# A second layer dealt out anew over the engines: TensorE one step ahead, two normalisations moved to ScalarE, the filler matmuls taken out of the steps, and the last wait moved to SyncE

## The chip, the cores and the metric

The kernel runs on one core of a Trainium2 chip. The core has a matmul engine (TensorE, PE in the profile; PEld is its weight load), a vector engine (VectorE, DVE), an activation engine (ScalarE, ACT), a general engine (GpSimd, POOL) and SyncE (SP), which here only issues transfers. Each engine takes its instructions in the order in which they are written and they meet by semaphores. The metric is the device time of one execution, in microseconds (us), lower is better.

## What is computed

Three layers over a residual of 1024 tokens (16 sequences of 64) of 512 features. The first is a cross attention over 512 context rows per sequence. The second, which the change rewrites, works on the normalised residual:

```python
V = x
K = jnp.exp(_linear(x, Wk1, bk1))
K_cum = jnp.cumsum(K, axis=1) + 1e-06
S = jnp.cumsum(K * V, axis=1) / K_cum
Q = jax.nn.sigmoid(_linear(x, Wq1, bq1))
O_ar = S * Q
E = jnp.concatenate([zero, V[:, 1:, :] - O_ar[:, :-1, :]], axis=1)
qk2_in = jnp.concatenate([zero, x[:, :-1, :]], axis=1)
K2 = _ma_k_activation(_linear(qk2_in, Wk2, bk2))
S2 = jnp.cumsum(K2 * E, axis=1)
...
return _linear(O_ar + O_ma, Wproj, bproj)
```

The third normalises again, picks 2 of 8 experts for each token by a router, and adds the experts' gated products to the residual.

## The kernel before, in words

float32 products are made of three matmuls on pairs of high and low parts (`split_matmul`), so every operand has a `_hi` made by ScalarE and a `_lo` made by VectorE (or GpSimd).

The second layer goes over the 1024 tokens in four steps of 256 tokens (two tiles of 128 rows); `g` is the step. The features are split in two units, `u`, of 256 features each. One step needs: the two normalised tiles (`xn2`), turned by TensorE (`turned2`), copied out as `x2T`, `x2T_hi`, `x2T_lo`; for each unit three products (`unit_products`: keys, queries, second keys; 24 matmuls of 256 columns each); ScalarE's exp and tanh of them; then on VectorE a chain of dependent operations, whose semaphore `links` counts them: the running sum of keys (`key_sum`), the 1e-6 added to it, its reciprocal (`key_inv`), the running sum of key times value (`value_sum`; the product `key_value` is GpSimd's), the quotient (`state`), `o_ar2`, `err`, `key_err`, a running sum `err_sum`, `o_ma2`, `mixed_out`. ScalarE rounds that to `o_hi`, VectorE takes the rest as `o_lo` (`mixed_rest`). With both units there, TensorE makes the projection (`second_output`, 24 matmuls of 512 columns), VectorE adds it to the residual and normalises a third time (`third_stats`, `third_means`, `third_normed`), with a power taken by GpSimd (`third_norm`); TensorE turns the result (`normed_turned`), ScalarE copies it out (`x3T`) and TensorE makes the router's logits (`router_logits`), 8 columns wide.

Steps 1 and 2 are one hardware loop, steps 0 and 3 stand outside it. The order on each engine is written by hand in its function `step`. TensorE makes step `g`'s first products, the projection of step `g-1`, step `g`'s second products, and the logits of step `g-1`. Where TensorE waits it is given small matmuls by an identity (`keep_warm`), whose results nobody reads. The bias of the projection is added to the residual by GpSimd ahead of the projection (L497). GpSimd also copies the third normalised rows aside (L487), and SyncE stores them from there.

Behind the layer stand the routing, a chain of small operations, and the experts, for which SyncE streams weights. At the end GpSimd scatters each tile's result into the output by an indirect transfer and waits for the last of them.

Of the kernel before, what the change touches and what calls it, by code (L numbers as in the profile page):

```python
# [5 lines left out]
P = 128  # L6
# [24 lines left out]
LINKS = 11  # L31
# [17 lines left out]
def program(nc, x, ctxT, mask, wq, bq, wk, wv, bv, wf, bf, wq1, bq1, wk1, bk1, wk2, bk2, wproj, bproj, router,  # L49
# [5 lines left out]
    with ExitStack() as stack:  # L55
# [21 lines left out]
        meanvar2, rstd2 = sb("meanvar2", [P, NT, 2], F32), sb("rstd2", [P, NT], F32)  # L77
        stats3, meanvar3, rstd3 = sb("stats3", [P, 2, 6], F32), sb("meanvar3", [P, 2, 2], F32), sb("rstd3", [P, 2], F32)
# [50 lines left out]
        with ExitStack() as b_scope:  # L129
            def sbb(name, shape, dt):  # L130
# [8 lines left out]
            x2T_hi, x2T_lo = sbb("x2T_hi", [P, C, STEP], F32R), sbb("x2T_lo", [P, C, STEP], F32R)  # L139
            xn2 = sbb("xn2", [P, 2, D], F32)  # L140
            unit = [P, 2 * STEP]
            key_exp, query_tanh, key2_tanh, key_value, mixed_out = (
                [sbb(f"{n}{u}", unit, F32) for u in range(2)]
                for n in ("key_exp", "query_tanh", "key2_tanh", "key_value", "mixed_out"))
            key_sum, key_inv, value_sum, state, o_ar2, err, key_err, err_sum, o_ma2 = (
                sbb(n, unit, F32) for n in ("key_sum", "key_inv", "value_sum", "state", "o_ar2", "err", "key_err", "err_sum",
                                            "o_ma2"))
            o_hi, o_lo = sbb("o_hi", [P, C, STEP], F32R), sbb("o_lo", [P, C, STEP], F32R)
            carry, bproj_row = sbb("carry", unit, F32), sbb("bproj_row", [P, D], F32)
            xn3_now, x3T = sbb("xn3_now", [P, 2, D], F32), sbb("x3T", [P, 2, D], F32)  # L150
# [25 lines left out]
            turn2 = [keys1[0], queries1[0]]  # L176
            swap = [placed(b_scope, "psum", f"swap{n}", [P, 512], F32) for n in range(2)]

        with ExitStack() as c_scope:
# [31 lines left out]
            "l2_hi", "l2_lo", "wp_split", "xn3_stored", "bproj_in", "tables_made", "order_made"))  # L211
        bn2, mv2, rstd2_step, rstd2_done, xn2_done = (sem(n) for n in ("bn2", "mv2", "rstd2_step", "rstd2_done", "xn2_done"))
        bn3, mv3, rstd3_step, rstd3_done, xn3_done, xn3_kept = (
            sem(n) for n in ("bn3", "mv3", "rstd3_step", "rstd3_done", "xn3_done", "xn3_kept"))
        t2_mm, t2_hi, t2_lo, l2_mm, l2_act, kv_done, links, o_hi_done, o_lo_done = (
            sem(n) for n in ("t2_mm", "t2_hi", "t2_lo", "l2_mm", "l2_act", "kv_done", "links", "o_hi_done", "o_lo_done"))
        bproj_added, wp_mm, l2_done, col_scaled = (sem(n) for n in ("bproj_added", "wp_mm", "l2_done", "col_scaled"))
# [39 lines left out]

        def steps(engine, step):

            step(0)  # L260
            with engine.Fori(1, STEPS - 1) as g:
                step(g)
            step(STEPS - 1)
# [42 lines left out]
        def _(sp):  # L306
# [34 lines left out]
            for n in range(4):  # L341
                if n >= 2:
                    sp.wait_ge(l2_lo, n - 1)
                sp.dma_start(l2_raw[n % 2][:, :, :], weights[n].rearrange("p (c n) -> p c n", c=C)).then_inc(l2_in[n], 16)
                if n == 1:
                    sp.wait_ge(o_done, NT)
                    sp.dma_start(bproj_row[:, :], bproj.partition_broadcast(P)).then_inc(bproj_in, 16)
# [8 lines left out]
            def normed_row(i):  # L356
                sp.wait_ge(xn3_kept, i + 1)
# [21 lines left out]
            with sp.Fori(1, EXPERTS) as e:  # L379
                for n in range(4):  # L380
                    sp.wait_ge(piece_lo[n], e * PIECE_PARTS[n])
                    piece(e, n)

        @block.gpsimd
        def _(pool):
# [7 lines left out]
            nc.gpsimd.memset(eps_tile[:, :], EPS).then_inc(zeros_made, 1)  # L393
            pool.wait_ge(zeros_made, 7)
# [38 lines left out]
            def second_norm(n, tiles):  # L433
                pool.wait_ge(mv2, tiles.stop)
                nc.gpsimd.tensor_scalar(rstd2[:, tiles], meanvar2[:, tiles, 1], EPS, None, ALU.add).then_inc(rstd2_step, 1)
# [32 lines left out]
            def third_norm(g):  # L468
                pool.wait_ge(mv3, g * 2 + 2)
                nc.gpsimd.tensor_tensor(rstd3[:, :], meanvar3[:, :, 1], eps_tile[:, :], ALU.add).then_inc(rstd3_step, 1)  # L470
# [3 lines left out]
            def key_times_value(g, u):  # L474
                n = g * 2 + u
                pool.wait_ge(l2_act, n * 3 + 1)
                if not at_start(g):
                    pool.wait_ge(links, (n - 1) * LINKS)
# [1198 lines left out]
```

## Time and profile before

| what | value |
|---|---|
| three runs, median | 1148.2 us (1146.28 to 1150.23) |
| the profiled execution | 1151.95 us; span 1150.2 us |
| TensorE busy | 1099.7 us, 96% |
| VectorE busy | 889.8 us, 77% |
| ScalarE busy | 590.2 us, 51% |
| GpSimd busy | 214.9 us, 19% |
| second layer, first `key_sum` to last logits | 629.84 to 774.25 us of the span |

The span is the time from the first to the last instruction of the profiled execution; a busy TensorE counts the filler matmuls too. A stage is a stretch of the span between two marks; here the marks are the starts of `key_sum` of unit 0 in each step, the end of the last `mixed_out` and the end of the last logits.

### The profile page before, as it was taken

To read this page: it belongs to the slowest core of one execution; us is meant where nothing else is said; L and a number is where in the kernel's file an instruction comes from. 1 tells how busy PE (TensorE), PEld (TensorE's weight loads), DVE (VectorE), ACT (ScalarE), POOL (GpSimd) and SP (SyncE) were. 2 spreads that over 40 slices of the span, in tenths; PEclk is the share of its full clock that TensorE was granted. 3 is DMA by queue.
4 is the path that set the end of the run, shared out by engine and by line. 5 is a ranking of instruction groups with operands and counts; after the bars stand their busy time and mean duration, and the time that the engine had idled before them with its cause. 6 is when DMAs were issued, how large, how long until landed. Compare 5 with 4: busy or idle time off the path is not lost.

```text
span 1150.2 us, 18952 instructions
## 1 busy us (share of the span) xinstructions
PE 1099.7 (96%) x5862; PEld 938.8 (82%) x5863; DVE 889.8 (77%) x1703; ACT 590.2 (51%) x1092; POOL 214.9 (19%) x200
## 2 busy tenths in 40 slices
PE   5999999999999999999989899988999999999995
PEld 4788888888888888888868889978788888888884
DVE  6599899998989989899887998968367666466461
ACT  3677667677766667666644322232154534344330
POOL 2411100111101111001103223122123233132231
PEclk9999999999999999999998979988999999999998
DMA  6211011110111110111012200073355656366211
GB/s 229 92 47 38 10 46 46 46 46 3 43 46 46 46 45 2 44 46 46 1 68 89 74 1 0 1 292 136 126 187 171 230 179 211 96 216 203 70 32 17
DMA packets 20245, 96.73 MB, mean 84 GB/s; under 512 B 4256, under 2 KB 4272, under 8 KB 13040
## 3 DMA queue, kind: packets, MB, share of 16 engines
q1 hardware_dynamic: 15152, 86.54, 21.0%
q0 software_dynamic: 5056, 9.72, 4.4%
q8 instruction: 20, 0.33, 0.1%
q14 instruction: 17, 0.14, 0.0%
HBM read 87.85 MB, written 9.18 MB: 84 GB/s over the span
## 4 chain that ended last, share of the span: by engine, by line
PE 80%; DVE 11%; ACT 3%; issue 3%; DMA 1%; DVEq 0%; POOL 0%; ACTq 0%; SPq 0%; POOLq 0%
PE proj L1302 11%; PE proj L1303 10%; PE proj L1304 10%; PE turn L1419 3%; PE gate L1302 3%; PE up L1304 3%; PE gate L1303 3%; PE up L1302 3%; PE gate L1304 3%; PE up L1303 3%; PE y_ps L1303 3%; PE y_ps L1304 3%; PE y_ps L1302 3%; PE mix L1363 3%; PE score L1409 2%
## 5 line engine op out<-in xcount | busy, mean ns | idle before, releaser
L831 DVE TENSOR_TENSOR w_lo<-w_raw,w_hi 128x2048 fp32r<-128x2048 f32 x48 | 108.4, 2290 | 46.1 <-ACT w_hi L765 26.5
L414 POOL TENSOR_TENSOR qbd_lo<-qT,qbd_hi 32x256 fp32r<-32x256 f32 x64 | 47.8, 747 | 477.1 <-PE score L1410 454.3
L672 ACT ACTIVATE keys<-proj 64x512 fp32r<-64x512 f32 x128 | 75.9, 593 | 103.5 <-PE proj L1304 101.8
L765 ACT ACTIVATE w_hi<-w_raw 128x2048 fp32r<-128x2048 f32 x48 | 90.1, 1910 | 51.3 <-PE y_ps L1304 32.4
L800 ACT ACTIVATE gate_tanh<-gate 128x512 f32<-128x512 f32 x38 | 22.7, 598 | 162.0 <-PE up L1304 162.0
L1302 PE MATMUL proj<-ctx_hi,wk_hi 128*128 128x512 f32 x256 | 101.8, 397 | 1.9 <-issue 0.8
L1302 PE MATMUL proj<-wv_hi,ctx_hi 128*128 128x512 f32 x256 | 103.0, 402 | 0.0
L1303 PE MATMUL proj<-wv_lo,ctx_hi 128*128 128x512 f32 x256 | 100.5, 393 | 0.0
L1304 PE MATMUL proj<-wv_hi,ctx_lo 128*128 128x512 f32 x256 | 100.3, 392 | 0.0
L1303 PE MATMUL proj<-ctx_lo,wk_hi 128*128 128x512 f32 x256 | 100.1, 391 | 0.0
L1304 PE MATMUL proj<-ctx_hi,wk_lo 128*128 128x512 f32 x256 | 100.0, 391 | 0.0
L929 DVE CUSTOM_DVE_ANT_0 soft<-score,mask_add 128x512 f32<-128x512 f32 x128 | 86.0, 688 | 18.0 <-issue 14.2
L677 ACT ACTIVATE soft<-soft,neg_max 128x512 f32<-128x512 f32 x128 | 92.2, 724 | 13.3 <-DVE neg_max L929 12.2
L831 DVE TENSOR_TENSOR keys<-proj,keys 64x512 fp32r<-64x512 f32 x128 | 88.1, 688 | 11.5 <-ACT keys L672 8.6
L681 ACT ACTIVATE pt_both<-turn 128x512 fp32r<-128x512 f32 x128 | 72.8, 596 | 37.4 <-PE turn L1419 37.0
L831 DVE TENSOR_TENSOR pt_both<-turn,pt_both 128x512 fp32r<-128x512 f32 x128 | 86.3, 684 | 3.0 <-ACT pt_both L681 2.0
L528 POOL DMA_INDIRECT out<-y_sb,added_to x19 | 45.0, 2370 | 229.8 <-DVE y_sb L1254 229.8
L1241 DVE SCALAR_TENSOR_TENSOR silu<-gate_tanh,gate 128x512 f32<-128x512 f32 x38 | 26.1, 688 | 72.3 <-ACT gate_tanh L800 72.1
L1363 PE MATMUL mix<-pt_both,v_both 128*128 128x256 f32 x512 | 73.6, 290 | 2.2 <-DVE aT L964 2.2
L941 DVE TENSOR_SCALAR soft<-soft,row_inv 128x512 f32<-128x512 f32 x128 | 70.0, 547 | 4.5
L1363 PEld LDWEIGHTS mix<-pt_both,v_both 128*128 128x128 f32 x512 | 66.9, 191 | 7.6 <-DVE aT L964 2.4
L1419 PE MATMUL turn<-ident,soft 128*128 128x128 f32 x512 | 69.7, 275 | 0.0
(263 smaller groups left out, 2857.3 us busy)
## 6 DMA issues: line engine op xcount, KB each, us to landing
w_raw<-in_gate_up SPq DMA_DIRECT2D x16, 2048.0 KB, 8.0
ctx_raw<-in_ctxT SPq DMA_DIRECT2D x16, 1024.0 KB, 4.8
w_raw<-in_down SPq DMA_DIRECT2D x16, 1024.0 KB, 6.4
mask_raw<-in_mask SPq DMA_DIRECT2D x32, 128.0 KB, 2.5
l_raw<-in_wk SPq DMA_DIRECT2D x2, 1024.0 KB, 6.0
normed_rows<-xn SPq DMA_DIRECT2D x8, 256.0 KB, 9.0
out<-resid SPq DMA_DIRECT2D x8, 256.0 KB, 9.1
resid<-in_x SPq DMA_DIRECT2D x2, 512.0 KB, 3.7
```

The source lines that it names most:

```text
L672: nc.scalar.activation(keys[own, j, half, :], proj[u % 2][own, :], ACT.Copy).then_inc(kv_hi, 1)
L677: nc.scalar.activation(probs[:, j % 4, :], scores[:, j % 2, :], ACT.Exp, bias=neg_max[:, j:j + 1], scale=-1.0, accum_out=row_sum[:, j:j + ...
L681: nc.scalar.activation(pt_both[:, 0, j, :, :], turn[j % 2][:, :].rearrange("p (c n) -> p c n", c=C), ACT.Copy).then_inc(pt_hi_done, 1)
L765: nc.scalar.activation(hi, raw, ACT.Copy).then_inc(piece_hi[n], 1)
L831: return nc.vector.tensor_tensor(out_lo, whole, hi.bitcast(F32), ALU.subtract)
L929: nc.vector.tensor_tensor_reduce(out=scores[:, j % 2, :], in0=score[j % 2][:, :], in1=mask_add[:, :], scale=-SCALE, scalar=3e38, op0=ALU.a ...
L941: nc.vector.tensor_scalar(probs[:, j % 4, :], probs[:, j % 4, :], row_inv[:, j:j + 1], None, ALU.mult).then_inc(p_done, 1)
L1302: pe.matmul(out_, l_hi, r_hi, start=first, stop=False)
L1303: pe.matmul(out_, l_hi, r_lo, start=False, stop=False)
L1304: return pe.matmul(out_, l_lo, r_hi, start=False, stop=last)
L1363: last = pe.matmul(mix[k % 2][:, 256 * n:256 * n + 256], v_both[:, kt, m, :, :].rearrange("p l n -> p (l n)"), pt_both[:, :, m, kt, :], st ...
L1419: last = pe.transpose(turn[j % 2][:, P * kt:P * kt + P], probs[:, j % 4, P * kt:P * kt + P], ident[:, :])
```

## The change

All four steps are written out. TensorE makes the products of step `g+1` during step `g`, and turns `x2T` of step `g+2`; `x2T_hi` and `x2T_lo` have two buffers. `keep_warm` goes out of `unit_product` (but for the very first), `second_output`, and `normed_turned` of steps 0 and 1. The second and the third normalisation go from VectorE (one operation per tile) to ScalarE (two dependent operations per tile, an add of the negated mean and a product); ScalarE also adds the 1e-6 (`key_sum_eps`). The bias of the projection becomes two matmuls of one row each per tile (`bproj_rows`), split in high and low parts. GpSimd loses the bias addition and the copy of normalised rows, and gains the negated means. `key_value` and `mixed_out` have one buffer in place of two, and `value_sum` shares one with `err_sum`. The wait for the last scatter goes from GpSimd's end to SyncE's.

```diff
-            pool.wait_ge(last_landed, 16)
...
+            sp.wait_ge(last_landed, 16)
...
+            def second_normed(g, t):
...
+                nc.scalar.activation(xn2[:, t, :], resid[:, i, :], ACT.Identity, bias=minus_mean2[:, i:i + 1]).then_inc(xn2_centred, 1)
+                act.wait_ge(xn2_centred, i + 1)
+                nc.scalar.activation(xn2[:, t, :], xn2[:, t, :], ACT.Copy, scale=rstd2[:, i:i + 1]).then_inc(xn2_done, 1)
...
+            for g in range(STEPS):
+                if g:
+                    key_sum_eps(g, 0)
+                    if g >= 2:
+                        normed_turned(g - 2)
+                        router_logits(g - 2)
+                for k in range(3):
+                    gate(g, 1, k)
+                if g == 0:
+                    l2_weight(3, wp_hi)
...
+                mixed_high(g, 0)
+                if g < STEPS - 1:
+                    gate(g + 1, 0, 0)
+                    gate(g + 1, 0, 1)
...
+                key_sum_eps(g, 1)
+                if g < STEPS - 1:
+                    gate(g + 1, 0, 2)
...
+                if g:
+                    for t in range(2):
+                        third_normed(g - 1, t)
...
+            for g in range(STEPS):
+                key_scan(g, 0)
+                if g:
+                    mixed_rest(g - 1, 1)
...
+                chain_middle(g, 0)
+                chain_back(g, 0)
+                if g:
+                    second_output(g - 1)
...
+                key_scan(g, 1)
+                mixed_rest(g, 0)
+                chain_middle(g, 1)
+                if g < STEPS - 2:
                     for t in range(2):
-                        turned2(g + 1, t)
...
+                        turned2(g + 2, t)
+                chain_back(g, 1)
...
             def second_output(g):
                 pe.wait_ge(wp_split, 1)
-                if not at_start(g):
...
+                pe.wait_ge(o_lo_done, g * 2 + 2)
+                if g:
                     pe.wait_ge(lg_out, g * 2)
-                for link in (7, 8, 9, 10, 11):
-                    pe.wait_ge(links, (g * 2 + 1) * LINKS + link)
-                    keep_warm(swap[0], 3 if link < 11 else 4)
-                pe.wait_ge(o_lo_done, g * 2 + 2)
                 for t in range(2):
+                    bproj_rows(t)
...
+            for g in range(STEPS):
+                if g:
+                    second_output(g - 1)
+                if g < STEPS - 1:
+                    unit_products(g + 1, 0)
+                if g < STEPS - 2:
+                    for t in range(2):
+                        turned2(g + 2, t)
+                if g < STEPS - 1:
+                    unit_products(g + 1, 1)
+                if g:
+                    normed_turned(g - 1)
+                    router_logits(g - 1)
```

The second half of a step on VectorE, last step, before:

```order
L1026 SCALAR_TENSOR_TENSOR key_sum<-carry,key_exp 128x512
L1028 TENSOR_SCALAR key_sum<-key_sum 128x512
L1030 RECIPROCAL key_inv<-key_sum 128x512
L1092 TENSOR_SCALAR xn_now<-resid,meanvar,rstd 128x512 x2
L1036 SCALAR_TENSOR_TENSOR value_sum<-carry,key_value 128x512
L1038 TENSOR_TENSOR state<-value_sum,key_inv 128x512
```

The same place in step 1 of the changed kernel, on VectorE:

```order
L1056 SCALAR_TENSOR_TENSOR key_sum<-carry,key_exp 128x512
L1097 SCALAR_TENSOR_TENSOR o_lo<-mixed_out,o_hi 128x512
L1062 SCALAR_TENSOR_TENSOR value_sum<-carry,key_value 128x512
L1064 RECIPROCAL key_inv<-key_sum 128x512
L1066 TENSOR_TENSOR state<-value_sum,key_inv 128x512
L875 TENSOR_TENSOR x2T_lo<-x2T,x2T_hi 128x4x128 x2
```

The addition of 1e-6 and `xn_now` are gone, and `o_lo` and the running sum of values stand between the sum of keys and its reciprocal.

ScalarE in step 0, before (`wp_hi` is the high part of the projection's weights, for which GpSimd then makes `wp_lo`):

```order
L704 ACTIVATE x2T<-queries 128x4x128
L727 ACTIVATE o_hi<-mixed_out 128x512
L697 ACTIVATE wp_hi<-l_raw 128x2048
```

The same place in the changed kernel, ScalarE in step 0:

```order
L731 ACTIVATE key_exp<-keys,bk_col 128x256 x2
L731 ACTIVATE query_tanh<-queries,bq_col 128x256 x2
L731 ACTIVATE key_tanh<-keys,bk_col 128x256 x2
L685 ACTIVATE wp_hi<-l_raw 128x2048
L740 ACTIVATE o_hi<-mixed_out 128x512
L731 ACTIVATE key_exp<-keys,bk_col 128x256 x2
L731 ACTIVATE query_tanh<-queries,bq_col 128x256 x2
L719 ACTIVATE key_sum<-key_sum,key_eps 128x512
```

`wp_hi` now stands ahead of `o_hi` of the first unit, and two activations on the next step's products stand ahead of the 1e-6 for the second unit.

TensorE around the router, in the loop before (the row above the first is the last of a unit's products, the row behind the last the first of the next unit's):

```order
L1304 MATMUL keys<-x2T_hi,wk_lo 128x256
L1309 MATMUL swap<-ident 128x128 x10
L1497 MATMUL swap<-ident,xn_now 128x128 x8
L1443 MATMUL keys<-ident,xn 128x128 x4
L1443 MATMUL queries<-ident,xn 128x128 x4
L1504 MATMUL swap<-router_sb,x3T 128x8 x8
L1309 MATMUL keys<-ident 128x128 x7
L1302 MATMUL keys<-x2T_hi,wk_hi 128x256
```

The same place in the changed kernel, from the last products of step 2 to the projection of step 1:

```order
L1314 MATMUL keys<-x2T_hi,wk_lo 128x256
L1517 MATMUL swap<-ident,xn 128x128 x8
L1524 MATMUL swap<-router_sb,x3T 128x8 x8
L1488 MATMUL swap<-bproj_hi,ones_r 128x512
L1489 MATMUL swap<-bproj_lo,ones_r 128x512
L1312 MATMUL swap<-wp_hi,o_hi 128x512
```

The small matmuls by the identity are gone, the projection follows the router, and it begins with the two bias rows.

## Rows read from the trace of the kernel before

**Rows 1.** Windows: stage, us, busy PE, PEld, DVE, ACT, POOL (count), PEclk, DMA.

```profile
629.84:658.60 28.76, 24.96 (x202) 23.94 (x200) 27.37 (x27) 9.12 (x18) 7.28 (x3) 1.00 0.20 74
658.60:694.31 35.71, 33.23 (x204) 31.74 (x205) 32.40 (x36) 9.22 (x22) 9.11 (x8) 0.81 0.00 1
694.31:730.78 36.47, 36.47 (x292) 35.49 (x291) 32.67 (x36) 9.48 (x23) 9.15 (x8) 1.00 0.00 0
730.78:759.90 29.12, 28.09 (x190) 25.78 (x189) 28.29 (x31) 6.01 (x15) 11.05 (x8) 0.92 0.32 113
759.90:774.25 14.35, 12.54 (x79) 10.61 (x77) 5.13 (x11) 5.67 (x7) 2.31 (x4) 0.93 0.77 302
```

**Rows 2.** Timeline of VectorE, last step: start, duration, operation.

```profile
730.78 1.23 DVE L1026 TENSOR_TENSOR_SCAN key_sum<-carry,key_exp 128x512 f32<-128x512 f32 x1
732.04 1.31 DVE L1028 TENSOR_SCALAR key_sum<-key_sum 128x512 f32<-128x512 f32 x1
...
743.40 1.28 DVE L1076 TENSOR_TENSOR resid<-swap,resid 128x512 f32<-128x512 f32 x2
...
746.04 0.69 DVE L1067 SCALAR_TENSOR_TENSOR o_lo<-mixed_out,o_hi 128x512 fp32r<-128x512 f32 x1
```

**Rows 3.** Groups of instructions, second layer: count, busy us, mean ns, idle before.

```profile
L1092 DVE TENSOR_SCALAR xn_now<-resid,meanvar,rstd 128x512 f32 (+1 forms) x8 | 5.8, 766 | 3.3 <-POOL rstd L472 3.3
...
L727 ACT ACTIVATE o_hi<-mixed_out 128x512 fp32r<-128x512 f32 x8 | 5.1, 631 | 62.0 <-DVE mixed_out L1062 53.8 <-PE swap L1304 8.3
```

**Rows 4.** Timeline of ScalarE, GpSimd and VectorE around `wp_lo`, and one `key_value`.

```profile
643.32 1.90 ACT L697 ACTIVATE wp_hi<-l_raw 128x2048 fp32r<-128x2048 f32 x1
...
645.30 4.74 POOL L503 TENSOR_TENSOR wp_lo<-l_raw,wp_hi 128x2048 fp32r<-128x2048 f32 x1 [9.93 <-ACT wp_hi L697]
...
648.86 2.25 DVE L1036 TENSOR_TENSOR_SCAN value_sum<-carry,key_value 128x512 f32<-128x512 f32 x1
...
749.00 1.26 POOL L479 TENSOR_TENSOR key_value<-key_exp,x2T 128x512 f32<-128x512 f32 x1
```

**Rows 5.** Timeline of TensorE: two products 24 matmuls apart, and two routers.

```profile
632.95 0.28 PE L1302 MATMUL queries<-x2T_hi,wq_hi 128*128 128x256 f32 x1
...
635.83 0.28 PE L1302 MATMUL keys<-x2T_hi,wk_hi 128*128 128x256 f32 x1
...
682.27 3.42 PE L1504 MATMUL swap<-router_sb,x3T 128*128 128x8 f32 x16
...
753.61 2.25 PE L1504 MATMUL swap<-router_sb,x3T 128*128 128x8 f32 x16 [0.23 <-ACT x3T L733]
```

**Rows 6.** Timeline of TensorE around two stretches at the lower clock.

```profile
584.41 0.39 PE L1304 MATMUL proj<-wv_hi,ctx_lo 128*128 128x512 f32 x1
587.58 0.52 PE L1409 MATMUL score<-keys,qbd_hi 128*128 128x512 f32 x1 [2.78 <-DVE neg_max L929]
...
591.29 0.39 PE L1302 MATMUL proj<-wv_hi,ctx_hi 128*128 128x512 f32 x1
...
757.15 0.63 PE L1304 MATMUL swap<-wp_hi,o_lo 128*128 128x512 f32 x1
757.58 0.63 PE L1302 MATMUL swap<-wp_hi,o_hi 128*128 128x512 f32 x1
```

**Rows 7.** Timeline of VectorE and TensorE at the last projection.

```profile
760.60 0.69 DVE L1067 SCALAR_TENSOR_TENSOR o_lo<-mixed_out,o_hi 128x512 fp32r<-128x512 f32 x1 [0.69 <-ACT o_hi L727]
...
763.59 0.48 PE L1302 MATMUL swap<-wp_hi,o_hi 128*128 128x512 f32 x1
...
766.20 0.39 PE L1304 MATMUL swap<-wp_hi,o_lo 128*128 128x512 f32 x1
```

**Rows 8.** Timeline of VectorE ahead of the first `key_sum`.

```profile
626.97 2.96 DVE L1006 TENSOR_SCALAR xn<-resid,meanvar,rstd 128x512 f32<-128x512 f32 x2
```

**Rows 9.** Timeline of GpSimd at the end; transfers: engine, count, us to landing.

```profile
1139.97 1.57 POOL L528 DMA_INDIRECT out<-y_sb,added_to  x1 [6.35 <-DVE y_sb L1254]
...
out<-y_sb,added_to POOLq DMA_INDIRECT x4, 4.8
```

More of the change, by code:

```diff
@@ L724, in mixed_high @@
                 act.wait_ge(links, n * LINKS + LINKS)
[L725 removed]
+                if u == 0 and g:
                     act.wait_ge(wp_mm, g * 2)
[L727 removed]
+                nc.scalar.activation(o_hi[:, 2 * u:2 * u + 2, :], mixed_out[:, :].rearrange("p (c n) -> p c n", c=2),
                                      ACT.Copy, scale=0.5).then_inc(o_hi_done, 1)
@@ new lines, in unit_product @@
+            def unit_product(g, u, k):
+                n = g * 2 + u
+                ps, hi, lo = ((keys1[u], wk1_hi, wk1_lo), (queries1[u], wq1_hi, wq1_lo), (keys2[u], wk2_hi, wk2_lo))[k]
+                if n == 0 and k == 0:
+                    pe.wait_ge(t2_hi, 2)
+                    keep_warm(keys2[0], 4)
+                    pe.wait_ge(t2_hi, 4)
+                    keep_warm(keys2[0], 3)
+                if k == 0:
+                    pe.wait_ge(t2_lo, g * 2 + 2)
+                    if g:
+                        pe.wait_ge(l2_act, (n - 1) * 3)
+                    if g >= 2 and u == 0:
+                        pe.wait_ge(t2_hi, g * 4 + 4)
+                if g == 0 and u == 0:
+                    pe.wait_ge(l2_hi, k + 1)
+                    keep_warm(ps, 5 if k else 2)
+                if g == 0:
+                    pe.wait_ge(l2_lo, k + 1)
+                for m in range(2):
+                    e = slice(P * (2 * u + m), P * (2 * u + m) + P)
+                    for c in range(C):
+                        last = split_matmul(ps[:, STEP * m:STEP * m + STEP], hi[:, c, e], lo[:, c, e],
+                                            x2T_hi[g % 2][:, c, :], x2T_lo[g % 2][:, c, :], c == 0, c == C - 1)
+                last.then_inc(l2_mm, 1)
@@ L1472, in second_output, with bproj_rows @@
+            def unit_products(g, u):
+                for k in range(3):
+                    unit_product(g, u, k)
+            def bproj_rows(t):
+                pe.wait_ge(bproj_split, 3)
+                pe.matmul(swap[t][:, :], ones_r[:, :], bproj_hi[:, :], start=True, stop=False)
+                pe.matmul(swap[t][:, :], ones_r[:, :], bproj_lo[:, :], start=False, stop=False)
             def second_output(g):
                 pe.wait_ge(wp_split, 1)
-                if not at_start(g):
+                pe.wait_ge(o_lo_done, g * 2 + 2)
+                if g:
@@ L1523, in _ @@
             pe.wait_ge(o_done, NT)
-            steps(pe, step)
+            unit_product(0, 0, 0)
+            for t in range(2):
+                turned2(1, t)
+            unit_product(0, 0, 1)
+            unit_product(0, 0, 2)
+            unit_products(0, 1)
+            for g in range(STEPS):
+                if g:
+                    second_output(g - 1)
+                if g < STEPS - 1:
+                    unit_products(g + 1, 0)
+                if g < STEPS - 2:
+                    for t in range(2):
+                        turned2(g + 2, t)
+                if g < STEPS - 1:
+                    unit_products(g + 1, 1)
+                if g:
+                    normed_turned(g - 1)
+                    router_logits(g - 1)
             pe.wait_ge(lg_out, NT - 2)
```

325 lines of the change are left out of this document (134 added, 191 removed).

## The prediction

> **What bounds the kernel now.** I began with the windows by stage, to see which engine is full in the layer that the change rewrites [rows 1]. From the first `key_sum` to the end of the last logits the layer takes 144.4 us. VectorE is busy 27.37 of 28.76 us in step 0, 32.40 of 35.71 in step 1, 32.67 of 36.47 in step 2 and 28.29 of 29.12 in step 3. TensorE looks as full, but its time holds the filler matmuls. What it must do in a step is less: 24 matmuls of a product take 2.88 us (632.95 to 635.83) [rows 5], so six take 17.3; the projection's 24 at 0.237 us (763.59 to 766.20 is eleven starts) [rows 7] take 5.7; a router takes 2.25 at the full clock [rows 5]; with some 2 us for transposes (estimate) that is about 27 us of 36. So the steps are VectorE's, and a change pays there by what it takes off VectorE or by which wait it ends. I then read VectorE's order of time for the price of one unit of the chain [rows 2].
>
> **Price of a unit.** From `key_sum` at 730.78 to the addition at 743.40 the chain takes 12.62 us with nothing else in it. The 1e-6 at 732.04 takes 1.31, with its gap 1.35; it leaves VectorE. `o_lo` at 0.69 comes between. That makes 12.0 us a unit, 24.0 a step. The two additions and two statistics take 2.64 (743.40 to 746.04) [rows 2]; with the two means, 2.8. Two `x2T_lo`, of `o_lo`'s kind and price, 1.3.
>
> **Step 1** then takes 24.0 + 2.8 + 1.3 = 28.1 us against 35.71, **-7.6**. What covers the moved work: ScalarE is busy 9.22 us in that step [rows 1] and gets at most ten operations of the price of `o_hi`, 0.63 [rows 3], so about 16 of 28. Where the 1e-6 comes back from ScalarE, VectorE meanwhile does `o_lo` and `value_sum`, about 1.9 us against 0.63. GpSimd's `key_value` (1.26 alone) [rows 4] can begin when `value_sum` of the unit before has ended, which is when VectorE enters the reciprocal, an operation of one operand.
>
> **Step 2** has no `x2T_lo`: 26.8 us of VectorE. Here TensorE comes late. After the turn of step 0 it has nothing: the router waits for ScalarE's copy `x3T`, which stands behind the 1e-6 of the new step. Counted from the step's start: `key_sum` 1.25, 1e-6 0.63, copy 0.63, router 2.25, logits 0.2, so the projection starts at 5.0. It has 28 matmuls with the four bias rows, 6.6 us; two products 5.8; tanh about 0.8; then the 1e-6 of the second unit, 0.6: 18.8. VectorE wants that at 12.0 + 2.8 + 1.25 + 0.69 + 1.2 = 17.9, so it waits 0.9 even at the full clock.
>
> Does the clock hold? At 584.41 the last matmul of a dense run starts, at 587.58 TensorE goes on after 2.78 us of idle time, and it is at full rate again from 591.29, 3.7 us later [rows 6]. At 757.15 to 757.58 the pitch is 0.43, the lower of the two levels (1.2 GHz), and full rate shows at 763.59 [rows 7], at most 6.4 us later. Step 1 of before stood at a granted clock of 0.81 [rows 1] with filler. The changed kernel leaves a gap of over 3 us ahead of the router, without filler, so I take a fall there. The router then takes 3.42 in place of 2.25 [rows 5], 1.2 more, and of the 3.7 to 6.4 us the router fills about 3, so 0.7 to 3.4 us of the projection run at half rate, which costs 0.3 to 1.7; I take 1.0. VectorE's wait becomes 0.9 + 1.2 + 1.0 = 3.1, the step 29.9 against 36.47, **-6.6**; at the full clock 27.7. The Trainium skill (TensorE: Matmul & The Clock Gate, "Part 1: The HAM clock gate") says that the low rate is the default and that sustained activity lifts it. By that the 29.9 stands, and rows 6 agree; it speaks against taking the filler out.
>
> **Step 3** has 24.0 + 2.8 = 26.8. The projection of step 2 ends at 5.0 + 6.6 = 11.6 at the full clock, when VectorE is still in the chain; after a fall it ends at 13.8, and the second addition wanted it at 12.7: 1.1. So 27.9 against 29.12, **-1.2**.
>
> **Step 0** gets longer. Its first unit takes 12.0 (the low part of the bias stands in `o_lo`'s place), and `key_value` of unit 1 falls on the operations behind the reciprocal, up to 1.26, I take 1.2. For the second unit, TensorE starts the third product with VectorE's first `key_sum` (both wait for the same weights), so four products end at 11.5 and the tanh at 12.3. Now `wp_hi` stands ahead of `o_hi`: 1.90 us, to 14.2, and GpSimd's `wp_lo` of 4.74 starts then [rows 4], to 19.0. VectorE wants `o_lo` at 13.2 + 1.25 = 14.45. In the trace `wp_lo` runs from 645.30 to 650.04, and `value_sum`, started at 648.86, ends at 651.11, 1.07 after it, though it takes 1.2 elsewhere: VectorE's operation of two operands waited for GpSimd's to end. So `o_lo` waits till 19.0, 4.5 us; before, this time lay under the reciprocal. The 1e-6 of that unit, behind the next step's first two products, is ready at 18.7 and costs nothing more. The step: 13.2 + 12.0 + 1.3 + 4.5 = 31.0 against 28.76, **+2.2**. The Trainium skill (SBUF — State Buffer, "SBUF: two separate sides") calls the port pair that the two engines share an exclusive lock, held for the whole instruction; by that the 4.5 stand, and rows 4 agree. Without a lock the sum below would be 4.5 lower.
>
> **Ahead of step 0** the two `xn` of 2.96 us leave VectorE's way to the first `key_sum` [rows 8], but ScalarE takes four operations ahead of the first weights, which delays the last residual row and behind it the last weights' transfer. Between 0 and -2.96; I take **-1.4**, the middle.
>
> **The tail** (14.35) [rows 1]. The last normalisation is four operations of 0.63, 2.5 us, in place of two of 0.77, 1.5 [rows 3], and GpSimd has one more small operation: +1.2. Before, `o_lo` ended at 761.29 and TensorE came 2.3 later, since it was still at the low rate with the first half [rows 7]; between 0 and that again, I keep it. **+1.2.**
>
> **The end.** The last scatter is issued at 1139.97 for 1.57 us and lands about 4.8 after issue [rows 9]; the span ends at 1150.2. GpSimd can close its part during the landing only: at most 3.2 us gained, and nothing excludes a few tenths lost. No row shows who closes last; I take **-0.5**, near the lower bound, since waits on SyncE and GpSimd alike end in hundredths. The experts and the routing are as before and move as a whole. The smaller buffers (`key_value`, `mixed_out`) cost nothing as long as the orders above hold; if `o_hi` came late, as in step 0, the next `key_value` would too.
>
> **Sum:** -1.4 + 2.2 - 7.6 - 6.6 - 1.2 + 1.2 - 0.5 = -13.9 us. The profiled execution has a span of 1150.2 and a device time of 1151.95, which would be 1136.3 and 1138.0; it lies 3.75 above the median of the three runs, so for the median 1148.2 - 13.9 = 1134.3. I say **1134 us**.
>
> **Rivals.**
> The clock holds through the gaps: step 2 27.7, step 3 26.8, and TensorE is in time in the tail (-2.3). That is 5.6 better: 1128.7. For it speaks that step 2 of before stood at 1.00; against it the two stretches of rows 6.
> The clock falls longer and oftener, also where the projection of step 0 waits for its `o_lo`: each fall costs the full 6.4 us at half rate, 3.2 and the router's 1.2. About 2.2 more in steps 2 and 3 each, 1 in step 1 and 2 in the tail: 1141.7.
> The shared port costs in every unit: if GpSimd's `key_value` and small powers fell on VectorE's operations of two operands, not under the reciprocal, eight times 1.3 would be lost, and 1.2 of that is in my sum: 1143.4 alone, and with the longer falls 1146 to 1150, no change. The reciprocal's place speaks against it.
> Slower: TensorE stays at the low level through the steps without filler. Its six products take 34.6 us, the projection 28 x 0.43 = 12.0, the router 3.4: 50 us in steps 1 and 2, 28 more than before for both, and with the other terms 1148.2 + 28 = 1176. It decides from where TensorE's step passes 36 us: about 28 at the full rate with the bias rows, 8 to spare, so 16 us of a step at half rate. The falls seen lasted 3.7 to 6.4.
>
> **Chances.** Forecast 0.50, clock holds 0.20, longer falls 0.18, port or both, no change 0.07, slower 0.05. 0.3% or 3.4 us is about what a measurement of this kernel can tell from no change. Faster 0.88, same 0.07, slower 0.05. The range reaches to the clock rival below and past the longer falls above: 1125 to 1143; the forecast's own, 1131 to 1138.
>
> **What would show it.** Steps of 28 us for step 1, near 30 for step 2, and 31 for step 0 between the starts of `key_sum` of unit 0; a wait of over 4 us ahead of the first `o_lo` while `wp_lo` runs; a granted clock near half at the two routers and the start of the projections behind them; waits of VectorE at the second reciprocal of step 2. The prediction is wrong if TensorE's clock holds or does not come back, if `wp_lo` does not hold up `o_lo`, or if ScalarE's order holds up a unit that I have as covered.

## The result, and the profile after

The changed kernel takes 1142.5 us (median of 20 runs, 1140.21 to 1150.03) against 1149.54 us (20 runs, 1146.28 to 1152.08) for the kernel before. The ratio is 0.9951, 95% interval 0.994 to 0.9961: by it 5.6 us faster (the two medians lie 7.0 apart), where the sum of the forecast was 13.9. The direction held and 1142.5 lies just inside the range of 1125 to 1143, but half of the gain or more is missing, and one term of the sum accounts for most of what is missing: the tail.

The profiled execution of the changed kernel took 1148.54 us (span 1146.8), 6.0 above the median. Part of what its rows show is therefore peculiar to it; where other kernels below have the same code in a stage, their lengths stand beside it.

The windows by stage of the changed kernel, cut as in [rows 1] (steps 0 to 3, then the tail from the end of the last `mixed_out` to the last logits; the column after POOL's is the granted clock):

```profile
630.43:661.24 30.81, 29.92 (x248) 29.72 (x248) 29.09 (x25) 13.94 (x26) 7.66 (x3) 1.00 0.19 69
661.24:688.54 27.30, 25.40 (x182) 23.46 (x183) 26.71 (x32) 14.60 (x28) 5.73 (x5) 1.00 0.00 1
688.54:719.97 31.43, 29.08 (x189) 25.93 (x188) 26.38 (x29) 11.30 (x24) 5.70 (x5) 0.89 0.00 1
719.97:747.79 27.82, 22.53 (x111) 18.04 (x109) 26.26 (x29) 10.44 (x22) 4.46 (x4) 0.81 0.53 189
747.79:771.01 23.22, 20.70 (x99) 16.22 (x98) 3.69 (x9) 8.45 (x11) 1.09 (x3) 0.79 0.34 132
```

The first four rows are near what was forecast (31.0, 28.1, 29.9, 27.9), step 2 with 1.5 us too much. The fifth is not: 23.22 us in place of 14.35, with VectorE busy 3.69 of it and the clock at 0.79. VectorE's timeline at the start of the tail shows one wait that fills half of it:

```profile
747.10 0.69 DVE L1092 SCALAR_TENSOR_TENSOR mixed_out<-o_ma,o_ar 128x512 f32<-128x512 f32 x1
748.49 0.69 DVE L1097 SCALAR_TENSOR_TENSOR o_lo<-mixed_out,o_hi 128x512 fp32r<-128x512 f32 x1 [0.70 <-ACT o_hi L740]
760.46 0.69 DVE L1105 TENSOR_TENSOR resid<-swap,resid 128x512 f32<-128x512 f32 x1 [11.28 <-PE swap L1314]
```

TensorE's timeline says what it did in those 11.28 us (a bias row, the last matmul of the projection's first half, the filler, the first matmul of the second half):

```profile
746.98 0.79 PE L1488 MATMUL swap<-bproj_hi,ones_r 1*128 1x512 f32 x1 [0.27 <-ACT logits L751]
...
754.44 0.63 PE L1314 MATMUL swap<-wp_hi,o_lo 128*128 128x512 f32 x1
754.86 4.17 PE L1319 MATMUL keys<-ident 128*128 128x128 f32 x24
758.78 0.48 PE L1312 MATMUL swap<-wp_hi,o_hi 128*128 128x512 f32 x1
```

The last `o_lo` ends at 749.18, and the matmuls that need it start at 758.78, 9.6 us later; before, the same distance was 2.3 us [rows 7]. Three things fill it. The first half of the projection stands behind the router of step 2 and begins at 746.98. It runs at a pitch of 0.43, the lower level (1.2 GHz), so its 16 matmuls take 7.88 us (746.98 to 754.86); at the full rate the same 16 take 4.38 in an experiment below, 3.5 less. Then the filler, written to cover a wait for `o_lo`, is executed when `o_lo` has long been there: 3.92 us. The remaining 2.2 are the late begin.

The shared port, in VectorE's and GpSimd's timelines of step 0, is as forecast: `o_lo` lasts 4.70 us and ends when `wp_lo` does.

```profile
645.58 4.70 DVE L1097 SCALAR_TENSOR_TENSOR o_lo<-mixed_out,o_hi 128x512 fp32r<-128x512 f32 x1 [1.20 <-ACT o_hi L740]
```
```profile
645.10 4.63 POOL L495 TENSOR_TENSOR wp_lo<-l_raw,wp_hi 128x2048 fp32r<-128x2048 f32 x1 [5.82 <-ACT wp_hi L685]
```

In step 2 VectorE waits twice (second addition, second reciprocal), 4.36 us in all:

```profile
703.75 0.69 DVE L1105 TENSOR_TENSOR resid<-swap,resid 128x512 f32<-128x512 f32 x1 [2.19 <-PE swap L1314]
...
711.05 3.35 DVE L1064 RECIPROCAL key_inv<-key_sum 128x512 f32<-128x512 f32 x1 [2.17 <-ACT key_sum L719]
```

The last scatter, which answers to [rows 9], is GpSimd's; the span ends 7.39 us after its issue, at 1146.8, where it was 10.23 before:

```profile
1139.41 1.58 POOL L517 DMA_INDIRECT out<-y_sb,added_to  x1 [6.35 <-DVE y_sb L1264]
```

All of it together, in us against the kernel before. "Same code elsewhere" is the length, less before's, in the other kernels below that leave the stage as the change has it.

| stage | forecast | profile | same code elsewhere |
|---|---|---|---|
| to the last `aT_hi` (607.80, now 609.43) | 0 | +1.6 | +0.5 to +1.6 |
| `aT_hi` to the first `key_sum` (22.04, now 21.00) | -1.4 | -1.0 | +0.4 to +0.5 (below) |
| step 0 | +2.2 | +2.05 | +2.0 to +2.1 |
| step 1 | -7.6 | -8.4 | -6.2 to -8.4 |
| step 2 | -6.6 | -5.0 | -5.1 to -6.4 |
| step 3 | -1.2 | -1.3 | -1.0 to -2.3 |
| tail | +1.2 | +8.9 | +4.3 to +7.2 |
| routing, 15.53 both | 0 | 0 | 0 to +0.9 |
| first expert tile (40.63, now 43.53) | 0 | +2.9 | -0.2 to +2.9 |
| other tiles | 0 | -0.2 | -0.2 |
| end | -0.5 | -2.8 | -2.7 to -3.0 |

Before rounding, the profile's column sums to -3.4, the difference of the two spans. The stretch to the first `key_sum` has two lengths in either kernel, and the granted clock in it goes with them (1.00 in the short ones, 0.91 to 0.92 in the long): 20.79 (in the experiment that leaves it as before) and 22.04 before, 21.00 and 22.4 to 22.6 after. Like held against like, the change made it 0.2 to 0.5 us longer; the -1.0 pairs a long one with a short one. The first expert tile, which the change doesn't touch, is longer by a lower granted clock: 0.90 in the changed kernel, 0.97 in another execution with the same code there.

```profile
786.54:830.07 43.53, 40.11 (x187) 33.88 (x187) 23.18 (x22) 8.25 (x12) 8.60 (x7) 0.90 0.46 170
```
```profile
779.38:819.97 40.59, 37.16 (x187) 31.47 (x187) 23.19 (x22) 8.26 (x12) 8.58 (x7) 0.97 0.49 182
```

The first row is the changed kernel's, the second that of the first experiment.

### The profile page after: what moved, and what is told of

The parts are those of the page before. It is cut to its first block, busy times and chain, and to the rows that moved or that the text cites. A ratio compares the mean times of both kernels' runs of the same rounds, so it can differ in the third digit from the quotient of the medians.

```text
span 1146.8 us, 18535 instructions
## 1 busy us (share of the span) xinstructions
PE 1092.4 (95%) x5714; PEld 923.3 (81%) x5715; DVE 874.2 (76%) x1680; ACT 617.7 (54%) x1134; POOL 198.2 (17%) x191
## 4 chain that ended last, share of the span: by engine, by line
PE 81%; DVE 10%; ACT 4%; issue 3%; POOL 1%; DMA 0%; DVEq 0%; ACTq 0%; SPq 0%; POOLq 0%
PE proj L1312 11%; PE proj L1314 10%; PE proj L1313 10%; PE turn L1429 3%; PE gate L1312 3%; PE gate L1313 3%; PE gate L1314 3%; PE up L1314 3%; PE up L1313 3%; PE up L1312 3%; PE y_ps L1312 3%; PE y_ps L1314 3%; PE y_ps L1313 3%; PE mix L1373 3%; PE score L1419 2%
## 5 line engine op out<-in xcount | busy, mean ns | idle before, releaser
L760 ACT ACTIVATE w_hi<-w_raw 128x2048 fp32r<-128x2048 f32 x48 | 90.0, 1909 | 51.2 <-PE y_ps L1314 32.1
L665 ACT ACTIVATE soft<-soft,neg_max 128x512 f32<-128x512 f32 x128 | 92.1, 724 | 13.2 <-DVE neg_max L973 12.0
```

Source lines behind the costliest of these rows:

```text
L665: nc.scalar.activation(probs[:, j % 4, :], scores[:, j % 2, :], ACT.Exp, bias=neg_max[:, j:j + 1], scale=-1.0, accum_out=row_sum[:, j:j + ...
L760: nc.scalar.activation(hi, raw, ACT.Copy).then_inc(piece_hi[n], 1)
```

## The experiments

All ratios are to the kernel before, to be held against 0.9951 (that of the last scatter's wait alone against 1). Of the single moves on the changed kernel only the first, the half projection, is faster with an interval clear of the change's (0.994 to 0.9961). The intervals of the others overlap or touch it, so what is read from them is the stage in one profile each.

**First half of the last projection ahead of the router.**

```
+            # on TensorE, after the filler that waits for bn3 of step 2
+            if g == STEPS - 2:
+                last_half(0)          # bias rows and c = 0, 1 into queries1[0], queries1[1]
...
+            last_half(1)              # c = 2, 3, after the twelve filler matmuls
```

> The changed kernel, with the first half of the last projection (the four bias rows and the twelve matmuls on the first half of o_hi and o_lo) put on TensorE ahead of the turn of step 2 and its router, in two banks of PSUM of its own. Theory (TensorE is late in the tail because that half stands behind the router, half of it at the low clock level, with twelve filler matmuls behind it): the half runs from about 737.8 to 742, while TensorE had waited; the second half starts within 1 us of the last o_lo; the tail, from the end of the last mixed_out to the last logits, falls from 23.2 us to about 14; ratio to the kernel before 0.987 to 0.991, against 0.9951 for the change. Rival (the clock alone makes the tail long, the order does not matter): the second half still runs at half rate, the tail stays at 19 to 21 us, ratio 0.992 to 0.995.

Measured: 1138.61 us, ratio 0.9902 (0.9882 to 0.9923). The tail's window and TensorE's rows (first bias row, filler, filler, second half):

```profile
748.67:763.86 15.19, 12.65 (x78) 10.79 (x76) 3.69 (x8) 8.45 (x11) 1.08 (x3) 0.92 0.52 202
```
```profile
738.73 0.47 PE L1489 MATMUL queries<-bproj_hi,ones_r 1*128 1x512 f32 x1 [0.86 <-issue]
...
743.11 1.28 PE L1320 MATMUL swap<-ident 128*128 128x128 f32 x10
...
747.32 4.55 PE L1320 MATMUL keys<-ident 128*128 128x128 f32 x24
751.62 0.47 PE L1313 MATMUL queries<-wp_hi,o_hi 128*128 128x512 f32 x1
```

The tail is 15.19, against 15.55 in the forecast, and the ratio falls by 0.0049, 5.6 us: two thirds of the 8.3 that the change had stayed behind the forecast. The first half takes 4.38 us (738.73 to 743.11), in time in which TensorE had waited. The second half still starts 1.6 us after its `o_lo` (750.05), since the filler runs till then: the theory's "within 1 us" missed by 0.6.

**No filler between the halves.**

```
-                    for link in (6, 8, 9, 10):
-                        pe.wait_ge(links, (2 * STEPS - 1) * LINKS + link)
-                        keep_warm(keys1[0], 3)
```

> The changed kernel without the twelve filler matmuls between the two halves of the last projection. Theory (they are executed when TensorE is already late, so they stand on the path, 3.9 us of it, and give back about 1.3 by the faster rate of the second half): tail 20.5 us in place of 23.2, ratio about 0.993. Rival (the filler is what lifts the clock again, and without it the second half and the last router run at half rate): second half 5.2 us in place of 2.8, router 3.4 in place of 1.9, tail 22.5 to 23.5, ratio 0.995 or above.

Measured: 1142.33 us, ratio 0.9948 (0.9928 to 0.9968), as the change itself. Its profile has the shorter tail:

```profile
748.93:766.97 18.04, 15.54 (x70) 11.57 (x69) 3.69 (x9) 8.44 (x11) 1.08 (x3) 0.78 0.45 174
```

18.04 is 5.2 less than in the changed kernel's profile, but only 0.6 to 3.6 less than in the four kernels below that have the change's tail (18.6, 20.5, 20.9, 21.6). TensorE was at full rate again from about 755.2 without the filler, so the rival's price did not come. The same profile had step 1 at 29.30 where the change had 27.30, which hides the gain in one execution. In time it is inconclusive: a gain of 2 us is within the interval. The first theory is borne out only so far that the filler is not what brings the rate back.

**The reciprocal ahead of `o_lo`.**

```
                 key_scan(g, 1)
-                mixed_rest(g, 0)
-                chain_middle(g, 1)         # value_sum, reciprocal, state
+                # step 0 only: reciprocal, mixed_rest, value_sum, state
```

> The changed kernel, where in the second unit of step 0 VectorE does the reciprocal ahead of o_lo and value_sum, so that an operation of one operand lies beside GpSimd's wp_lo (ScalarE adds the 1e-6 of that unit right behind o_hi). Theory (GpSimd's and VectorE's operations of two operands shut each other out, one of one operand goes on): the reciprocal keeps its 3.3 us beside wp_lo, o_lo falls from 4.70 to about 1.1, step 0 from 30.8 to about 27.7 us, ratio about 0.9924. Rival (GpSimd's long operation slows whatever VectorE does): the reciprocal is stretched to 5 us or more, step 0 stays above 30, ratio 0.9945 or above.

Measured: 1142.08 us, ratio 0.9934 (0.991 to 0.9958); step 0 is 28.84 us. VectorE and GpSimd:

```profile
647.24 3.35 DVE L1064 RECIPROCAL key_inv<-key_sum 128x512 f32<-128x512 f32 x1 [1.81 <-ACT key_sum L719]
650.51 0.82 DVE L1103 SCALAR_TENSOR_TENSOR o_lo<-mixed_out,o_hi 128x512 fp32r<-128x512 f32 x1
```
```profile
646.16 4.63 POOL L495 TENSOR_TENSOR wp_lo<-l_raw,wp_hi 128x2048 fp32r<-128x2048 f32 x1 [5.83 <-ACT wp_hi L685]
```

The reciprocal lies wholly beside `wp_lo` and keeps its length; `o_lo` ends half a microsecond after `wp_lo`. That settles the lock against a general slowdown. Step 0 is 2.0 shorter, not 3.1: the reciprocal waits 1.81 for its 1e-6. The Trainium skill (SBUF — State Buffer, "Summary: rules for kernel authors") says that a VectorE operation with two SBUF inputs and a GpSimd operation that reads SBUF block each other fully. The rows agree: 4.70 for `o_lo` with two inputs in the changed kernel, 3.35 here for the reciprocal with one, as elsewhere.

**The wait for the last scatter alone**, put into the kernel before:

```
             tiles_from(full)
-            pool.wait_ge(last_landed, 16)
...
+            sp.wait_ge(last_landed, 16)    # end of SyncE's program
```

> The kernel before with one part of the change alone: the wait for the last scatter is SyncE's, not GpSimd's. Theory (GpSimd closes its part of the program only after its wait, and that takes longer than on SyncE): from the issue of the last scatter to the end of the span 7.4 us in place of 10.2, ratio 0.9975. Rival (the difference of 2.8 us between the two profiles is the landing, which varies): 10.2 as before, ratio 1.000. The forecast had 0.5 us for this part, ratio 0.9996.

Measured: 1147.32 us, ratio 0.9985 (0.9974 to 0.9997). Its last scatter:

```profile
1138.21 1.57 POOL L529 DMA_INDIRECT out<-y_sb,added_to  x1 [6.34 <-DVE y_sb L1254]
```

The span ends at 1145.5, 7.29 later, against 10.23. All eleven profiles with the wait on SyncE show 7.3 to 7.6; the 10.23 is that of one profile. So the end gave 2.8 to 2.9 us; in time the interval allows 0.3 to 3.0.

**Filler back ahead of the routers of steps 0 and 1.**

```
             def normed_turned(g):
-                if g >= STEPS - 2:
+                if True:
                     pe.wait_ge(l2_done, g * 2 + 2)
                     keep_warm(swap[0], 3)
```

> The changed kernel with the filler matmuls put back ahead of the turns of steps 0 and 1 (twelve each, in the places where TensorE waits for the addition, the statistics, the reciprocal root and the centred row), where the change had left them out. Theory of the forecast (the gap without filler ahead of the router lowers the clock, and that costs VectorE a wait in steps 2 and 3): granted clock 1.00 through step 2, step 2 from 31.4 to about 28 us, the wait of about 0.9 us for the second addition in step 3 gone, ratio 0.991 against 0.9951. Rival (VectorE waits because TensorE has too much in a row behind the router, and the filler itself stands on the path): step 2 stays within 1 us of 31 at whatever clock, ratio 0.994 to 0.996.

Measured: 1147.62 us, ratio 0.9979 (0.9961 to 0.9997), slower than the change. Step 2's window, and VectorE's two waits in it:

```profile
690.60:721.20 30.60, 29.88 (x221) 27.60 (x220) 26.87 (x30) 11.41 (x24) 5.72 (x5) 1.00 0.00 1
```
```profile
704.97 0.69 DVE L1105 TENSOR_TENSOR resid<-swap,resid 128x512 f32<-128x512 f32 x1 [0.87 <-PE swap L1314]
...
712.26 3.35 DVE L1064 RECIPROCAL key_inv<-key_sum 128x512 f32<-128x512 f32 x1 [2.17 <-ACT key_sum L719]
```

The clock is 1.00, and step 2 is still 30.6 us. The first wait falls by 1.32; the second is 2.17 as it was. The ratio is above what either side expected. This does not show what the clock is worth, for the filler itself stands on the path, as the rival had it. Here are the first bias row and the last matmul of the projection in step 2, first in the changed kernel, then here with the filler ahead of them:

```profile
693.81 0.76 PE L1488 MATMUL swap<-bproj_hi,ones_r 1*128 1x512 f32 x1 [0.62 <-ACT logits L751]
...
703.33 0.39 PE L1314 MATMUL swap<-wp_hi,o_lo 128*128 128x512 f32 x1
```
```profile
691.75 2.40 PE L1319 MATMUL swap<-ident 128*128 128x128 f32 x20
...
697.69 0.46 PE L1488 MATMUL swap<-bproj_hi,ones_r 1*128 1x512 f32 x1 [0.47 <-ACT logits L751]
...
704.54 0.39 PE L1314 MATMUL swap<-wp_hi,o_lo 128*128 128x512 f32 x1
```

From the first to the last it takes 9.52 us with the fall and 6.85 at the full rate, 2.7 less; but it starts 7.09 us into the step in place of 5.27, and that takes 1.8 back. Step 3 of the run with the weights first (below) has neither filler nor fall: there the projection's first row stands 4.99 into the step and its last matmul 11.81, and VectorE does not wait for it. In step 2 of the changed kernel the last matmul stands at 14.79, 3.0 later. An estimate from these rows: without the fall the first wait (2.19) would be gone, the second 1.4, and step 2 about 28.5 us in place of 31.43.

In step 3 the filler also puts the projection later, 7.22 in place of 5.00, and the step takes 28.53 in place of 27.82. This profile has the long first expert tile too (43.50). Whether that is all that makes the kernel slower than the change is not shown.

**The 1e-6 of the second unit earlier** on ScalarE:

```
                     gate(g + 1, 0, 0)
+                key_sum_eps(g, 1)
+                if g < STEPS - 1:
                     gate(g + 1, 0, 1)
-                key_sum_eps(g, 1)
```

> The changed kernel with one move in ScalarE's order: the operation that adds the 1e-6 of a step's second unit stands ahead of the query tanh of the step after, not behind it. Theory (VectorE's second wait in step 2, 2.17 us before the reciprocal, comes from ScalarE's order: the 1e-6 waits behind a tanh that waits for two products; it is the same 2.17 at a granted clock of 1.00): that wait falls to under 0.3, step 2 to 28.0 to 29.3 us, and the wait of 0.6 to 2.1 before the same reciprocal of step 1 goes too; ratio 0.992 to 0.993 against 0.9951. Rival (the wait is TensorE's clock, as the forecast had it, and the tanh is only what shows it): the wait stays above 1.5, ratio 0.995.

Measured: 1140.8 us, ratio 0.9921 (0.9902 to 0.9941); step 2 is 27.83 us. VectorE there:

```profile
705.18 0.69 DVE L1104 TENSOR_TENSOR resid<-swap,resid 128x512 f32<-128x512 f32 x1 [0.96 <-PE swap L1313]
...
710.22 3.33 DVE L1063 RECIPROCAL key_inv<-key_sum 128x512 f32<-128x512 f32 x1
```

The second wait is gone. In the changed kernel ScalarE's timeline had shown the cause: the tanh waits for the second product, and the 1e-6 stands behind it.

```profile
709.57 0.84 ACT L731 ACTIVATE query_tanh<-queries,bq_col 128x256 f32<-128x256 f32 x2 [2.04 <-PE queries L1314]
710.30 0.72 ACT L719 ACTIVATE key_sum<-key_sum,key_eps 128x512 f32<-128x512 f32 x1
```

**Weights first, ahead of step 0.**

```
-            for t in range(2):
-                second_normed(0, t)
             l2_weight(0, wk1_hi)
+            for t in range(2):
+                second_normed(0, t)
...
+            l2_weight(2, wk2_hi)      # and on VectorE, wk2_lo
             for t in range(2):
                 turned2(1, t)
-            l2_weight(2, wk2_hi)
```

> The changed kernel with two moves ahead of the first step: ScalarE splits the first weights before the four operations of the second normalisation, and the third weights are split, on ScalarE and VectorE, before the turned rows of step 1. Theory (the change put six to eight ScalarE operations in front of the weights and behind that the transfers of the next ones, so the two xn taken off VectorE gave nothing): from aT_hi to the first key_sum 18.5 to 20 us in place of 21.0 to 22.5, ratio 0.993 against 0.9951. Rival (that stretch is bounded by the transfers from memory, which set when the third weights land): 21 to 22.5 us as before, ratio 0.995.

Measured: 1140.18 us, ratio 0.9927 (0.99 to 0.9954). The windows from `aT_hi` to the first `key_sum`, and of step 1:

```profile
609.20:628.96 19.76, 18.98 (x143) 17.67 (x144) 13.15 (x14) 18.15 (x29) 7.52 (x18) 0.99 0.32 107
658.76:688.25 29.49, 27.59 (x175) 24.52 (x176) 26.83 (x32) 14.59 (x28) 5.71 (x5) 0.88 0.00 1
```

19.76 against 21.0 to 22.6, with both moves together; how much each gave is not shown. ScalarE's four operations had stood ahead of the first weights, as the changed kernel's rows show (`aT_hi`, the first of the four, `wk_hi`, where `wk_hi` had followed `aT_hi` at 608.99 before):

```profile
609.43 1.28 ACT L637 ACTIVATE aT_hi<-aT,bv_col 128x128 fp32r<-128x128 f32 x4 [1.14 <-DVE aT L1008]
610.61 0.70 ACT L703 ACTIVATE xn<-resid,minus_mean 128x512 f32<-128x512 f32 x1
...
613.35 1.90 ACT L685 ACTIVATE wk_hi<-l_raw 128x2048 fp32r<-128x2048 f32 x1
```

**Several moves at once**: the first half ahead of the router, the reciprocal ahead of `o_lo` and the weights first, with half of the last filler and the last normalisation as two operations on VectorE:

```
-            for link in (6, 8, 9, 10):
+            for link in (6, 8):
...
+            nc.vector.tensor_scalar(xn3[:, NT - 2 + t, :], row(resid, NT - 2 + t), meanvar3[:, t, 0:1],
+                                    rstd3[:, t:t + 1], ALU.subtract, ALU.mult).then_inc(xn3_done, 1)
```

> The changed kernel with several moves at once: the first half of the last projection ahead of the router of step 2 in banks of its own, six of the twelve filler matmuls between the halves left out, the reciprocal of the second unit of step 0 ahead of o_lo, the weights first on ScalarE, and the last normalisation as two operations on VectorE in place of four on ScalarE. If the pieces add up: tail 15.2 less 1.6 (filler) less 1.3 (normalisation), about 12.3 us, step 0 28.8, the stretch to the first key_sum 1.5 to 2 us shorter; 0.9902 less 0.0065, ratio about 0.984. If the shorter stretches only bring TensorE's low clock elsewhere: tail 14 to 15 and steps 1 to 3 longer by 2 us, ratio 0.988 to 0.990.

Measured: 1129.65 us, ratio 0.9817 (0.9801 to 0.9834), 21 us faster than the kernel before and the best here. Steps 0 to 3 and the tail:

```profile
628.65:656.31 27.66, 27.66 (x234) 27.66 (x233) 26.19 (x26) 13.92 (x26) 8.80 (x3) 1.00 0.22 77
656.31:684.34 28.03, 26.81 (x181) 24.24 (x180) 26.82 (x31) 14.58 (x28) 5.72 (x5) 0.94 0.00 1
684.34:715.91 31.57, 30.27 (x197) 26.73 (x196) 26.25 (x29) 11.29 (x24) 5.69 (x5) 0.89 0.01 1
715.91:745.06 29.15, 25.72 (x134) 19.99 (x133) 26.24 (x29) 10.44 (x22) 4.43 (x4) 0.87 0.50 180
745.06:757.90 12.84, 10.38 (x61) 8.45 (x60) 4.72 (x11) 5.68 (x7) 1.09 (x3) 0.90 0.64 245
```

The tail came near the 12.3 of the expectation. Steps 1 to 3 take 88.8 us together, 2.2 more than in the changed kernel and 2.8 more than with the half projection alone, which is the part of the rival that came too.

Two more kernels, the first with the earlier 1e-6 on top of it, the second with filler ahead of the projection of step 0 as well:

> The kernel of all moves, with the 1e-6 of the second units also ahead of the query tanh. If the pieces add up: 2 to 3 us less than 1129.7, ratio 0.979 to 0.980. If VectorE then only waits for TensorE's next result: 0.9817 as without it.

Measured: 1132.6 us, ratio 0.984 (0.9824 to 0.9857). Step 2 falls to 29.27, and step 3 grows to 31.06: VectorE's wait for the second addition there is 2.92, behind a projection whose first half runs at 1.2 GHz. Of the 2.3 that step 2 gave, step 3 took 1.9. The ratio is neither of the two expected; its interval overlaps that of the kernel without the move.

> The kernel of all moves and the earlier 1e-6, with twelve filler matmuls in the one gap of TensorE ahead of the projection of step 0 (it waits there 1.2 to 3.4 us for the last o_lo). Theory (in some executions the clock falls in that gap, the projection of step 0 then runs at half rate and step 1 takes up to 29.5 us in place of 27.3): granted clock 1.00 in step 1, step 1 27.3 us, ratio 0.001 below that of the kernel without it. Rival (filler ends later than the gap and delays the projection): step 1 above 28, same ratio or higher.

Measured: 1133.16 us, ratio 0.9834 (0.9811 to 0.9857). Step 1 is 27.42, against 27.30 in the profile of the kernel without that filler: that execution had no fall to prevent, so this one tells nothing of the filler's worth.

## Why the forecast was wrong

**The failed step is the tail.** The forecast said: "Before, `o_lo` ended at 761.29 and TensorE came 2.3 later, since it was still at the low rate with the first half; between 0 and that again, I keep it. +1.2." It measured +8.9 in the profiled execution, +4.3 to +7.2 in four others. I took TensorE's lateness as a constant of the code, from the kernel before, and did not lay out its order anew. I had also read the 2.3 wrongly. In the kernel before, the first half ends and the filler begins at 761.41, only 0.1 after `o_lo`; the other 2.2 were filler, executed then too when `o_lo` had been there:

```profile
756.13 0.79 PE L1302 MATMUL swap<-wp_hi,o_hi 128*128 128x512 f32 x1 [0.27 <-ACT logits L738]
...
761.41 2.42 PE L1309 MATMUL keys<-ident 128*128 128x128 f32 x18
```

From these rows and those of the changed kernel, the growth from 2.3 to 9.6 us has three terms. The first half begins 0.8 us before the end of the last `mixed_out`, where it had been 3.8: 3.0. It takes 7.88 in place of 5.28, at the low rate both times, because it now has four bias rows: 2.6, which the forecast had in the steps but left out of the tail. The filler takes 3.92 in place of 2.18, twelve matmuls for nine and part of them at the low rate: 1.7. Behind the first term stands the chain in the last step that ends in the router (addition, statistics, three GpSimd operations, four ScalarE operations, turn, router). The step had become 1.3 us shorter and the chain had not: the router ended 25.1 us after the step's start before and 26.7 after, mostly because it ran at the low rate, 3.42 in place of 2.25. So it ended 1.1 us before the last `mixed_out`, where it had been 4.0. Putting the first half, with its bias rows, ahead of the router makes the tail 15.19, and that is shown, not argued; what each term would give alone is not.

**The clock** was a part of it: 3.5 of the 9.6 us of lateness lie in the first half's low rate. The forecast had that rate, but as something that the 2.3 already held; more than that was given only to the rival of longer falls, at 2 us. The measured time lies next to that rival's 1141.7, but by luck: it had 2.2 more than the forecast in steps 2 and 3 each, 32.1 and 30.1, where 31.43 and 27.82 were measured. Ahead of step 0's router the forecast had put a gap of over 3 us and a router at half rate; the gap was 1.73 and the router took 2.08. The fall came behind it, in the projection (granted clock 0.50 from 693 to 699).

**Step 2** was 29.9 forecast, 31.43 in the profile, 30.07 to 31.39 elsewhere. I had 3.1 us of waiting, 0.9 at the full clock and 2.2 more for the clock; measured are two waits, 4.36 in all. By the estimate made with the filler run, some 1.4 of that stays at the full rate and 3.0 are the fall's, 2.7 of them in the projection and hardly any in the router. That the fall costs VectorE a wait was right; both parts were too small. I had not seen that VectorE waits for the projection first. The 1e-6 then follows two products later, behind a tanh, and with the 1e-6 moved ahead of the tanh that second wait is gone.

**Ahead of step 0** the forecast took the middle of its bounds, -1.4. It came out as a loss of 0.2 to 0.5, and weights first turned that into 19.76 us, a gain. The bound had named the mechanism (ScalarE ahead of the first weights), but put nothing as its worst case where a loss was open.

**The end** was taken near its lower bound, -0.5, and gave 2.8, near the upper one. The argument for the low value, waits that end in hundredths, was about how a wait ends; what fills the 2.8 us no row shows.

**Right:** the price of a unit and with it steps 0, 1 and 3 (30.81, 27.30 and 27.82 against 31.0, 28.1 and 27.9), and the lock of the port. The lock's term was 4.5; measured are 5.2 us (1.20 of waiting for `o_hi` and 4.0 more in `o_lo` itself), and a first unit of 12.73 in place of 13.2 makes up most of the difference. Step 1 holds a fall too in some executions, in the projection of step 0, which waits for its last `o_lo`: with the weights first its two bias rows take 0.70 and 0.62, against 0.47 and 0.38 in the changed kernel, and the step 29.49. Where step 1 has a fall it takes 28.0 to 29.5 us; this much of the rival of longer falls came.

**Open:** the attention ahead of the layer, whose code is untouched, takes 0.7 us more from its first to its seventh `aT_hi` (417.3 before, 418.1 after, and 0.4 to 0.8 more in each later kernel with the change). No run here shows why.

## What to carry to other kernels

When a stage gets shorter, lay out the order of every engine that meets its end anew: a wait's size read from the old kernel is not a constant. A filler is free only while the wait it covers is there; written as a fixed count, it goes onto the path the moment its engine is late (2.2 us of it in the tail before, 3.9 after, though taking it out alone gained no time that stands clear of the noise), so it belongs behind the real work that could fill the same gap. An early result in an in-order engine's queue should not stand behind an operation that waits for something later.

## What the runs showed of the hardware

The closing wait on SyncE in place of GpSimd shortened the stretch from the last scatter's issue to the end of the span from 10.23 to 7.29 us with nothing else changed. VectorE's reciprocal of one operand ran 3.35 us beside a GpSimd operation, while one of two operands waited for 4. GpSimd's tiny operations were slower beside VectorE's as well: the negated mean and the two that make the reciprocal root of two columns took 1.03, 0.66 and 1.51 us beside VectorE's scans and `o_lo`, and 0.22, 0.20 and 0.71 in the tail, where VectorE had nothing to do. The first ends at 737.18, when VectorE's running sum of keys ends (737.17), which fits the same port; no run tests it.

```profile
736.15 1.03 POOL L475 TENSOR_SCALAR minus_mean<-meanvar 128x2 f32<-128x2 f32 x1 [9.34 <-DVE meanvar L1117]
737.15 0.66 POOL L476 TENSOR_TENSOR rstd<-meanvar,eps_tile 128x2 f32<-128x2 f32 x1
737.89 1.51 POOL L478 TENSOR_TENSOR rstd<-rstd,minus_half 128x2 f32<-128x2 f32 x1
...
764.20 0.22 POOL L475 TENSOR_SCALAR minus_mean<-meanvar 128x2 f32<-128x2 f32 x1 [24.80 <-DVE meanvar L1117]
764.38 0.20 POOL L476 TENSOR_TENSOR rstd<-meanvar,eps_tile 128x2 f32<-128x2 f32 x1
764.66 0.71 POOL L478 TENSOR_TENSOR rstd<-rstd,minus_half 128x2 f32<-128x2 f32 x1
```
